# One-hots stored once in bf16 and loaded by the sums over edges of a four-layer graph network

**Trace summary.** One profiled execution on the slowest core, in us unless ns is written; L12 is line 12 of the kernel. 1 busy time (PEld: TensorE's weight loads), 2 busy tenths in 40 slices (PEclk: granted clock), 3 DMA queues, 4 the chain that ended last, 5 costly groups with the idle time before them and its releaser, 6 DMA issues. The chain is left out here.

```text
span 10163.1 us, 132884 instructions
## 1 busy us (share of the span) xinstructions
PE 5060.8 (50%) x26068; PEld 4146.1 (41%) x26069; DVE 7006.0 (69%) x15119; ACT 3317.1 (33%) x7017; POOL 6047.1 (60%) x5966
## 2 busy tenths in 40 slices
PE   0110155555658888464734544463444464444444
PEld 0110134455627666353324443353444354444444
DVE  9969946666736666784226666777777787777778
ACT  5412225555612222482201111461111184111166
POOL 0037767777757777370027775354777565777745
PEclk9555556666656777697956565785555597555578
DMA  0002222222336666251885554242344243444434
GB/s 13 0 19 50 50 51 51 50 50 51 48 59 179 179 180 180 74 159 38 226 222 154 155 154 124 87 129 68 99 100 101 69 149 97 101 101 101 101 98 124
DMA packets 958787, 1027.54 MB, mean 101 GB/s; under 512 B 118102, under 2 KB 715903, under 8 KB 958707
## 3 DMA queue, kind: packets, MB, share of 16 engines
q1 hardware_dynamic: 740819, 586.17, 19.4%
q0 software_dynamic: 187936, 413.32, 18.3%
q10 hardware_dynamic: 29952, 27.28, 0.9%
HBM read 666.25 MB, written 360.04 MB: 101 GB/s over the span
## 5 line engine op out<-in xcount | busy, mean ns | idle before, releaser
L1104 PE MATMUL psum<-sb_qt,sb_fw 128*128 x6688 | 1714.9, 432 | 1784.6 <-DVE sb_xt L993 1762.7
L1104 PEld LDWEIGHTS psum<-sb_qt,sb_fw 128*128 128x128 f32 x6688 | 1459.9, 307 | 2018.9 <-issue 2018.9
L998 POOL DMA_INDIRECT sb_xt<-scr_tab_xl,sb_xt x1664 | 1664.8, 1000 | 709.9 <-issue 488.5
L1153 ACT ACTIVATE sb_fw<-psum 128x512 f32<-128x512 bf16 x840 | 501.4, 597 | 3820.7 <-PE psum L1098 3814.0
L989 POOL TENSOR_TENSOR sb_fw<-sb_iota,sb_dl 128x512 f32<-128x512 bf16 x832 | 1014.4, 1239 | 900.2 <-PEq L1413 485.5
L1422 PE MATMUL psum<-sb_xt,sb_fw 128*128 128x136 f32 (+1 forms) x6656 | 916.4, 295 | 539.2 <-ACT sb_fw L1450 255.3
L998 POOL DMA_INDIRECT sb_xt<-scr_tab_msg,sb_xt x832 | 804.8, 967 | 481.9 <-issue 231.0
L1422 PEld LDWEIGHTS psum<-sb_xt,sb_fw 128*128 128x128 f32 x6656 | 839.5, 200 | 616.9 <-ACT sb_fw L1450 526.1
L998 POOL DMA_INDIRECT sb_xt<-scr_tab_dst,sb_xt x880 | 854.7, 971 | 284.4 <-issue 262.6
L998 POOL DMA_INDIRECT sb_xt<-scr_tab_kv,sb_xt x832 | 810.5, 974 | 284.9 <-issue 228.9
L592 POOL DMA_INDIRECT sb_la<-in_edge_attr,sb_kept x672 | 710.3, 1057 | 284.3 <-issue 219.4
(11 more groups left out here) (405 smaller groups left out, 11150.8 us busy)
## 6 DMA issues: line engine op xcount, KB each, us to landing
sb_xt<-scr_spill SPq DMA_DIRECT2D x832, 256.0 KB, 3.2
scr_spill<-sb_xt SPq DMA_DIRECT2D x624, 256.0 KB, 2.4
scr_spill<-sb_tt SPq DMA_DIRECT2D x208, 256.0 KB
scr_tab_msg<-sb_fw SPq DMA_DIRECT2D x50, 1024.0 KB, 5.3
scr_tab_msg<-sb_fw SPq DMA_DIRECT2D x25, 2048.0 KB, 17.1
scr_attr<-sb_la SPq DMA_DIRECT2D x208, 128.0 KB, 1.8
sb_xt<-scr_attr ACTq DMA_DIRECT2D x208, 128.0 KB
sb_xt<-scr_tab_xl,sb_xt POOLq DMA_INDIRECT x1664
```

The costliest lines, as they stand in the source:

```text
L998: pool.indirect_dma_start(out=ring[:, j, :], out_offset=None, in_=table, in_offset=bass.IndirectOffsetOnAxis(ap=idx[:, j:j + 1], axis=0))\
L1104: m = pe.matmul(qps(b)[:, j, 0:qw], OHT[:, b, j, :], qt[:, bass.ds(tiles[j], 1), :].rearrange("p a q -> p (a q)"), start=True, stop=True)
L1153: act.activation(OHT[:, b, :, :], turned(b), ACT.Copy).then_inc(s_ohc.sem, 1)
```

**Timings so far.**

- time, median of 3: 10171.68 us (10170.67 to 10190.63)
- profiled execution: 10165.04 us, span 10163.1 us
- busy share of the span: PE 50%, PE weight load 41%, VectorE 69%, ScalarE 33%, GpSimd 60%
- mean granted clock of TensorE: 0.652 of full
- moved by DMA: 1027.54 MB, 101 GB/s over the span

**Computes.**

```python
# model 2 (L1, 8 heads); L2 and the two layers of L3 have the same shape of work
logits = jnp.sum(q[dst] * k_j, axis=-1) / np.sqrt(C)
m = jax.ops.segment_max(logits, dst, num_segments=n)
ex = jnp.exp(logits - m[dst])
denom = jax.ops.segment_sum(ex, dst, num_segments=n)
alpha = ex / denom[dst]
agg = jax.ops.segment_sum(alpha[..., None] * v_j, dst, num_segments=n)
```

**Change tried.** VectorE's bf16 one-hots of the second model's scores are stored to a DRAM buffer by SyncE, step by step, and VectorE waits for the store before it overwrites one of its two places. In all four sums the one-hots are loaded beside the spilled rows (128 KB beside each 256 KB), and ScalarE converts them to f32. GpSimd does nothing there any more. The f32 one-hots have eight places instead of four, and a load for step k + 2 now also waits for ScalarE's conversion of step k.

```diff
+        d_hot = nc_dram("hot", [G, P, C, P], BF16)
@@ scores, VectorE
                             dve.wait_ge(s_ohT.sem, i * T + k + 1)
+                            if mha:
+                                dve.wait_ge(s_hot[b].sem, i * (T // 2 * 16) + (k // 2 * 16 + 16))
                             one_hot(dve, OH16[:, b, :, :], dl, i * C + (k + 2) * U).then_inc(s_oh.sem, 1)
@@ scores, SyncE
+                    def keep_one_hots(i, k):
+                        b = k % 2
+                        sp.wait_ge(s_oh.sem, i * T + (k + 1))
+                        sp.sem_inc(s_gate3.sem, 1)
+                        sp.dma_start(d_hot[bass.ds(i, 1), :, k * U:(k + 1) * U, :].rearrange("g p c d -> (g p) c d"),
+                                     OH16[:, b, :, :]).then_inc(s_hot[b].sem, 16)
...
+                            if mha and not (last and k == T - 1):
+                                keep_one_hots(i + (k + 1) // T, (k + 1) % T)
                             if mha:
-                                sp.wait_ge(s_v.sem, i * (T * ops) + k * ops + 1)
+                                sp.wait_ge(s_v.sem, i * (T * ops) + (k * ops + 1))
+                                sp.sem_inc(s_gate3.sem, 1)
@@ places
-        OH4 = over(FW, 0, [T, U, P])
+        OH4, OH8 = over(FW, 0, [T, U, P]), over(TT, NT * (D + HD), [T, U, P])
+        OHB = over(TT, NT * (D + HD) + T * U * P, [T, U, P], BF16)
@@ aggregate
-            hot = lambda n: OH4[:, n]
+            hot = lambda n: OH4[:, n] if n < T else OH8[:, n - T]
...
-                                    ins = pe.matmul(sums(k)[:, j, 0:W], hot(n)[:, j, :], MSG[:, n, j, 0:W],
+                                    ins = pe.matmul(sums(k)[:, j, 0:W], hot(2 * k + e)[:, j, :], MSG[:, slot(k, e), j, 0:W],
@@ aggregate, GpSimd
-                    with pool.Fori(0, M) as m:
-                        for k in range(T):
-                            for e in range(2):
-                                pool.wait_ge(s_sum.sem, m * T + (k + 1))
-                                distance(pool, hot(slot(k, e)), dl, m * (2 * C) + (e * C + k * U)).then_inc(s_dist.sem, 1)
@@ aggregate, ScalarE
+                            act.wait_ge(s_sum.sem, m * T + (k - 1 + T))
                             for e in range(2):
                                 n, nth = slot(k, e), 2 * k + e
-                                act.wait_ge(s_dist.sem, m * (2 * T) + (nth + 1))
                                 if heads:
                                     act.activation(MSG[:, n, :, D:W], head(LA[:, bass.ds(m * 2 + e, 1), k * U:(k + 1) * U, :]), ACT.Copy)
-                                act.activation(hot(n), hot(n), ACT.Square).then_inc(s_sq.sem, 1)
-                                act.wait_ge(s_sq.sem, m * (2 * T) + (nth + 2))
-                                act.activation(hot(n), hot(n), ACT.Relu, bias=ones[:, 0:1], scale=-1.0)\
-                                   .then_inc(s_oh.sem, 1)
+                                act.wait_ge(s_hot[n].sem, m * landed + (16 * (k // 2) + 16))
+                                act.activation(hot(nth), OHB[:, n, :, :], ACT.Copy).then_inc(s_oh.sem, 1)
@@ aggregate, SyncE
+                            sp.dma_start(OHB[:, slot(k, e), :, :], d_hot[bass.ds(m * 2 + e, 1), :, k * U:(k + 1) * U, :]
+                                         .rearrange("g p c d -> (g p) c d")).then_inc(s_hot[slot(k, e)].sem, 16)
...
                             sp.wait_ge(s_v.sem, ready(m, k, 1))
+                            sp.sem_inc(s_gate.sem, 1)
+                            sp.wait_ge(s_oh.sem, m * (2 * T) + (2 * k + 2))
+                            sp.sem_inc(s_gate.sem, 1)
                             load(m + k // 2, (k + 2) % T)
```

More of the change, by code:

```diff
@@ L1022, in scores @@
             s_attr = [sem(f"{tag}_attr{k}") for k in range(T)]
+            s_hot, s_gate3 = [sem(f"{tag}_hot{b}") for b in range(2)], sem(tag + "_gate3")
             ops = {"mha": 3, "rules": 6, "gatv2": 4}[kind]
@@ L1193, in stored, with turn_of @@
                         sp.sem_inc(s_stored.sem, 1)
-                    sp.sem_inc(s_stored.sem, T)
-                    with sp.Fori(0, G) as i:
+                    def keep_one_hots(i, k):
[4 more added lines that the diff above has]
+                                     OH16[:, b, :, :]).then_inc(s_hot[b].sem, 16)
+                    def turn_of(i, last):
                         for k in range(T):
+                            if mha and not (last and k == T - 1):
+                                keep_one_hots(i + (k + 1) // T, (k + 1) % T)
                             if mha:
-                                sp.wait_ge(s_v.sem, i * (T * ops) + k * ops + 1)
+                                sp.wait_ge(s_v.sem, i * (T * ops) + (k * ops + 1))
+                                sp.sem_inc(s_gate3.sem, 1)
                             else:
@@ L1207, in _ @@
                         stored(i, T - 1)
+                    sp.sem_inc(s_stored.sem, T)
+                    if mha:
+                        keep_one_hots(0, 0)
+                    with sp.Fori(0, G - 1) as i:
+                        turn_of(i, False)
+                    turn_of(G - 1, True)
             for k in range(T):
@@ L1327, in aggregate @@
             landed = 32
-            s_oh, s_dist, s_sq = sem(tag + "_oh"), sem(tag + "_dist"), sem(tag + "_sq")
-            hot = lambda n: OH4[:, n]
+            s_oh, s_gate = sem(tag + "_oh"), sem(tag + "_gate")
+            s_hot = [sem(f"{tag}_hot{n}") for n in range(T)]
+            hot = lambda n: OH4[:, n] if n < T else OH8[:, n - T]
             slot = lambda k, e: (2 * k + e) % T
@@ L1364, in turn_of @@
                                 build(t, m + 1, 0)
-                            dve.wait_ge(s_sum.sem, m * T + (k + 3))
+                            dve.wait_ge(s_sum.sem, m * T + (k + 1 + T))
                             for j in range(U):
@@ L1412, in _ @@
                 def _(pe):
-                    pe.sem_inc(s_sum.sem, 2)
+                    pe.sem_inc(s_sum.sem, T)
                     with pe.Fori(0, M) as m:
@@ L1420, in _ @@
                                 for e in range(2):
-                                    n = slot(k, e)
-                                    ins = pe.matmul(sums(k)[:, j, 0:W], hot(n)[:, j, :], MSG[:, n, j, 0:W],
+                                    ins = pe.matmul(sums(k)[:, j, 0:W], hot(2 * k + e)[:, j, :], MSG[:, slot(k, e), j, 0:W],
                                                     start=e == 0, stop=e == 1)
                             ins.then_inc(s_sum.sem, 1)
-                @block.gpsimd
-                def _(pool):
-                    with pool.Fori(0, M) as m:
-                        for k in range(T):
-                            for e in range(2):
-                                pool.wait_ge(s_sum.sem, m * T + (k + 1))
-                                distance(pool, hot(slot(k, e)), dl, m * (2 * C) + (e * C + k * U)).then_inc(s_dist.sem, 1)
                 @block.scalar
                 def _(act):
-                    act.sem_inc(s_sq.sem, 1)
                     with act.Fori(0, M) as m:
                         for k in range(T):
+                            act.wait_ge(s_sum.sem, m * T + (k - 1 + T))
                             for e in range(2):
                                 n, nth = slot(k, e), 2 * k + e
-                                act.wait_ge(s_dist.sem, m * (2 * T) + (nth + 1))
                                 if heads:
                                     act.activation(MSG[:, n, :, D:W], head(LA[:, bass.ds(m * 2 + e, 1), k * U:(k + 1) * U, :]), ACT.Copy)
-                                act.activation(hot(n), hot(n), ACT.Square).then_inc(s_sq.sem, 1)
-                                act.wait_ge(s_sq.sem, m * (2 * T) + (nth + 2))
-                                act.activation(hot(n), hot(n), ACT.Relu, bias=ones[:, 0:1], scale=-1.0)\
-                                   .then_inc(s_oh.sem, 1)
+                                act.wait_ge(s_hot[n].sem, m * landed + (16 * (k // 2) + 16))
+                                act.activation(hot(nth), OHB[:, n, :, :], ACT.Copy).then_inc(s_oh.sem, 1)
                     if loops:
```

**Forecast.** VectorE was taken to set the step of the four sums over edges; 0.48 us saved on 416 steps gives about 200 us, less at most 10 us for added stores. Predicted 9975 us, range 9885 to 10120.

**Outcome.** The kernel now needs 1.1% less time.

| | before | after |
|---|---|---|
| time, median of 4 | 10175.19 us (10170.67 to 10190.63) | 10065.68 us (10063.75 to 10078.12) |
| ratio to before | 1 | 0.9892, 95% interval 0.9875 to 0.9909 |
| profiled span | 10163.1 us | 10062.4 us |
| moved by DMA | 1027.54 MB, 101 GB/s | 1163.95 MB, 116 GB/s |
| GpSimd busy, ScalarE busy | 6047.1 us, 3317.1 us | 5027.4 us, 2751.3 us |

The account below looks back on a forecast made before the run.

Parts of the forecast that it names:

- cause of the gain: Sums over edges: VectorE sets the step; GpSimd building distances beside it slows weightings to 1.005 us, against 0.69 without.
- forecast of 0.63 us a step: Sums over edges: VectorE's saving on two weightings a step, 2 x 0.31 us, once GpSimd is out.
- The term that was mis-sized: Sums over edges: some waits for loads, 0.15 us a step, as a step loads 768 KB instead of 512 KB.
- a step of 2.85 us: Sums over edges: expected step including load waits; 0.48 us saved on each of 416 steps, about 200 us.
- a nearly full pipe: Loads in the sums: full DMA use about 310 GB/s, so 768 KB takes 2.5 us, nearly VectorE's new step.
- the 3.33 us a step of the first: Step before the change, read from one sum of 104 steps and taken for all four sums over edges.
- The chances: Whole kernel: 0.85 faster, 0.05 the same, 0.10 slower.
- "the same": Whole kernel: the outcome of an unchanged time, given a chance of 0.05.
- 208 added stores: Second model's scores: stores of 128 KB, issued a step ahead of the wait on them, charged 10 us at most.
- "few stalls": Sums over edges before the change: VectorE's weightings and additions fill the step of 3.33 us with few stalls.
- The rival: Loads in the sums: only some 220 GB/s gets through, step 3.55 us, kernel 10270 us; chance of slower 0.10.
- VectorE's own step: Sums over edges: VectorE's step after saving 0.63 us, put at 2.7 us before waits for loads.

**Why the prediction was right, and which of its steps was mis-sized.**

**The cause of the gain was right.** The prediction said that VectorE sets the step of the sums over edges, that GpSimd's subtractions beside it make its weightings slow, and that without them a weighting takes 0.69 instead of 1.005 us. The weightings measure 0.691 us, with a longest of 0.695 instead of 1.589. Putting GpSimd's subtractions back, with nobody reading them, brought the mean to 0.999 us and the kernel to 1.0084 of the time before (1.0067 to 1.0101). The trace also shows what is not touched: VectorE's additions of products from PSUM, with one SBUF input, take 296 ns in the first sum with GpSimd busy and 296 ns without. The Trainium skill (SBUF — State Buffer, "Who interferes with whom") says that a VectorE instruction with two SBUF inputs contends with a GpSimd instruction that reads SBUF, and one with at most one SBUF input, outside the 2-port modes, does not. Both sides of it agree with these numbers; no run here varied what GpSimd reads. The forecast of 0.63 us a step was a little high: VectorE's busy time fell by 228 us in the four sums, 0.55 us a step.

**The term that was mis-sized is what the loads give back.** The prediction let 0.15 us a step go to load waits and forecast a step of 2.85 us, 0.48 us saved on 416 steps, 200 us. Measured are 3.18 us after 3.42 us: 0.24 us a step, 98 us in the four sums, 110 us in the kernel. VectorE's waits for loaded rows went from 1.5 to 210.4 us in the four sums, 0.50 us a step, over three times the forecast. Its other waits shrank meanwhile, so that it waits some 123 us more in all.

**Its mechanism was another one, too.** The prediction reckoned with a nearly full pipe, about 310 GB/s at full use. That rate may well be right (242 GB/s at a share of 0.77 gives 314 by the same division), but the pipe was not full. With eight places for the loaded rows and one-hots instead of four, and with the same bytes and the same issues, the DMA engines moved 274 GB/s in the first sum, the waits for loads vanished, the step fell to 2.82 us and the kernel to 0.9735 of before (0.9719 to 0.9751). What bound the changed kernel was the turnaround of a place: it is asked for again only after its weighting, behind up to three other issues of SyncE about 0.5 us apart, and lands some 4 us later; where it was read off the trace that loop is 6.57 us long, and it serves two steps. Its parts were moved in two more runs: with a quarter of the one-hot bytes the landing of the rows fell from 3.8 to 3.2 us and the step to 2.97 us; with half of the issues moved to ScalarE the step fell to 3.04 us, some of it lost again to later landing.

**The main cause of the measured outcome**, then: taking GpSimd out frees VectorE of 0.55 us a step, and the two-step turnaround of the loads, longer now by the one-hots' issues between and about 0.6 us of landing (3.2 to 3.8 us), takes more than half of it back.

**Where luck came in.** The prediction took all four sums at the 3.33 us a step of the first. The second was in fact at 3.63 us before and gave 44.9 of the 97.7 us; the other three gave 14.4, 17.8 and 20.6, which is 0.14 to 0.20 us a step where 0.48 was forecast. Had the second sum gained like them, the sums would have saved some 70 us (an estimate: 52.8 us for three, times 4/3), and the error would have been nearly a factor of three instead of two. The extra gain is no accident of one run, though: with GpSimd's subtractions put back the second sum was again the slowest, 390.4 us against 370.4 to 371.8, and in the four traces without them it lies within 7 us of the others. So it belongs to the change, but by a way that the prediction did not have: for the forecast it was luck. The granted clock of TensorE in it was 0.88 in both traces with the subtractions and 0.96 to 0.98 in those without; why is open. The chances fared worse than the range: the saving of 1.1% is clear of its interval (0.9875 to 0.9909), but if "the same" means within 2%, it fell where the prediction saw 0.05, and so did its own forecast of 9975 us, 1.9% below.

**Smaller terms.** The 208 added stores in the second model's scores were allowed 10 us; the stretch took 4.7 us more in this pair of traces, which is within the spread of the traces with the stores (1054.4 to 1065.1 us against 1059.2 before). The prediction's "few stalls" of VectorE before were 55 of 347 us in the first sum. The rival, that only some 220 GB/s would get through and a step take 3.55 us, did not happen.

**What to carry to other kernels.**

Where VectorE's instructions with two SBUF inputs have a wide spread of durations beside a busy GpSimd (0.63 to 1.59 us here), the short ones show what they would take alone: the median of 0.692 us before is, all but 0.001 us, the mean after. Taking the GpSimd work away, here by loading its result from DRAM, is worth the difference between the means, 0.31 us on each here. But when an engine gets faster, the lookahead of its loads gets shorter in microseconds: count the loop from a place's release over the issues queued ahead, the landing time under the new traffic and the use, and divide by the steps of lookahead (6.57 us / 2 = 3.28 us here, where VectorE's own step had been put at 2.7 us). If that exceeds the new step, more places are needed; free bandwidth, 23% of the DMA engines' time here, does not help.

**What was not expected of the hardware.**

Loads of 256 KB landed in 3.2 us in the median at 154 GB/s (a share of the DMA engines of 0.50, the kernel before), in 3.8 us at 242 GB/s (0.77, after the change) and in 4.0 us at 274 GB/s (0.85, with eight places), all in the first sum. With a quarter of the one-hot bytes it was still 3.2 us at 195 GB/s (0.68). So in these runs landing grew before the DMA engines were full.

The second sum, whose messages carry no head columns, was the slowest before although ScalarE and TensorE have less to do in it. Its matmuls had a mean of 317 ns against 287 in the first sum, and VectorE waited 37.7 us for their products against 16.6; the granted clock was 0.88 against 0.99, a mean of stretches at the two levels of 1.2 and 2.4 GHz (the line has the stretch, its length, the busy time of TensorE, its weight loads, VectorE, ScalarE and GpSimd, the clock, the DMA engines' share and GB/s):

```profile
6463.00:6841.00 378.00, 249.96 (x1664) 235.23 (x1664) 294.71 (x625) 267.98 (x408) 245.68 (x204) 0.88 0.45 142
```

After the change the same sum runs at 0.97 and 333.0 us; with GpSimd's subtractions put back it is at 0.88 and 390.4 us again. So the lower clock there comes with GpSimd's subtractions in both traces that have them. How the one leads to the other was not settled.
